# Mamba scan in a decoder kernel: rows of C broadcast by DMA from a DRAM buffer, products in two pairs of PSUM banks, the skip term on TensorE

### What is the reference?

```python
def _layernorm(x, axis=-1, eps=1e-05):
    m = jnp.mean(x, axis=axis, keepdims=True)
    v = jnp.var(x, axis=axis, keepdims=True)
    return (x - m) / jnp.sqrt(v + eps)

# D_INNER = 256, D_STATE = 16, DT_RANK = 8; x is (32, 128, 128)
def _mamba(x, in_w, conv_w, conv_b, xproj_w, dt_w, dt_b, A_log, D, out_w):
    xz = jnp.einsum('bld,ed->ble', x, in_w)
    u, z = jnp.split(xz, 2, axis=-1)
    ...
    u = jax.nn.silu(jnp.swapaxes(u_c, 1, 2))          # u_c: causal convolution of u, 4 taps
    x_dbl = jnp.einsum('bld,ed->ble', u, xproj_w)
    dt = jax.nn.softplus(jnp.einsum('blr,dr->bld', x_dbl[..., :DT_RANK], dt_w) + dt_b)
    Bm = x_dbl[..., DT_RANK:DT_RANK + D_STATE]
    Cm = x_dbl[..., DT_RANK + D_STATE:]
    A = -jnp.exp(A_log)
    dA = jnp.exp(dt[..., None] * A)
    dBu = dt[..., None] * Bm[:, :, None, :] * u[..., None]

    def step(h, ins):
        dA_t, dBu_t, C_t = ins
        h = dA_t * h + dBu_t
        y = jnp.einsum('bdn,bn->bd', h, C_t)
        return (h, y)
    ...
    y = jnp.swapaxes(ys, 0, 1) + u * D
    y = y * jax.nn.silu(z)
    return jnp.einsum('bld,ed->ble', y, out_w)
```

### What was edited?

Three things change. The rows of C no longer go through TensorE and ScalarE: the 16 rows are copied as float32 with the rows of dt into `frow`, written to a DRAM buffer `crow`, and SyncE starts for each state a transfer that broadcasts one row to the 128 partitions of `cs`. `pdb` takes the bank of `pc` and has two pairs of banks, and the product of a state has no wait for the scan before it. The skip term `u * D` is a matmul with a diagonal matrix that opens the accumulation in `py`; the sum is then copied to `y1` by ScalarE at the fifth state, and GpSimd gates it at the sixth.

```diff
--- before.py
+++ after.py
@@ -29,6 +29,7 @@
 LN_STEPS = 10
 
 DI, NS, DR, TAPS = 256, 16, 8, 4
+FP_ROWS = 3 * 2 * NS
 CH = DI // 128
 PAD = TAPS - 1
 
@@ -248,7 +249,7 @@
 
 def mamba_weights(nc, ctx, w):
     W = Weights(nc, ctx, "mw_")
-    NROW = 3 * 2 * NS + DR
+    NROW = FP_ROWS + DR + NS
 
     def both(name, shape):
 
@@ -270,7 +271,7 @@
         W.part(W.outw[:, d], w[p + "out_wT"])
     W.gamma = W.tile("gamma", [128, 1], w["gamma"])
     W.beta = W.tile("beta", [128, 1], w["beta"])
-    W.sel32 = W.tile("sel32", [96, 2 * NS], w["sel32"])
+    W.sel32 = W.tile("sel32", [96, NS], w["sel32"])
     return W
 
 
@@ -294,7 +295,7 @@
         wtap = A.sb("wtap", [128, 2, TAPS, DI])
         aexp = A.sb("aexp", [128, 2, CH, NS])
         aneg = A.sb("aneg", [128, 2, CH, NS])
-        sel = A.sb("sel", [96, 2 * NS, 128], BF16)
+        sel = A.sb("sel", [96, NS, 128], BF16)
 
         ve = A.sb("ve", [128, NB])
         r1sq = A.sb("r1sq", [128, NB])
@@ -304,6 +305,7 @@
         r1p = A.sb("r1p", [128, NB])
         mr1 = A.sb("mr1", [128, NB])
         nmean, mr12 = A.sb("nmean", [128, NB]), A.sb("mr12", [128, NB])
+        skip = A.sb("skip", [128, 2, CH, 128])
 
         xh = A.sb("xh", [128, GS, D])
         xnT = A.sb("xnT", [128, 2, GS, T + 2 * PAD])
@@ -312,7 +314,7 @@
         zs = [A.sb(f"zs{d}", [128, CH, GT]) for d in range(2)]
         bcrow = [A.sb(f"bcrow{d}", [96, GT], BF16) for d in range(2)]
         rest = A.sb("rest", [96, GT])
-        dtrow = A.sb("dtrow", [128, GT])
+        frow = [A.sb(f"frow{d}", [128, GT]) for d in range(2)]
         pre = A.sb("pre", [128, CH, GT])
         soft = A.sb("soft", [128, CH, GT])
         relu = A.sb("relu", [128, CH, GT])
@@ -327,24 +329,26 @@
         y1 = A.sb("y1", [128, CH, GT])
         ys = A.sb("ys", [128, CH, GT])
 
-        pdb = A.ps("pdb", [128, 3, GT])
-        pc = A.ps("pc", [128, GT])
+        crow_d = [nc.dram_tensor(f"crow{d}", [NROW - FP_ROWS - DR, GT], F32).ap() for d in range(2)]
+        pdb = A.ps("pdb", [128, 4, GT])
         py = A.ps("py", [128, CH, GT])
         pm = [A.ps(f"pm{k}", [128, GT]) for k in range(2)]
 
         names = """prep stats rstd xh_ready xres_ready lnT_mm lnT_ready z_mm z_raw u_mm us_ready zs_ready
-            row_mm row_hi row_rest row_mid row_low row_ready dtrow_ready dt_mm dt_abs dt_relu dt_soft dt_ready
-            du_ready b_mm c_mm c_ready da_ready db_ready h_ready hc_ready y_mm y1_ready ys_ready o_mm
+            row_mm row_hi row_rest row_mid row_low row_ready frow_ready dt_mm dt_abs dt_relu dt_soft dt_ready
+            du_ready skip_ready b_mm da_ready db_ready h_ready hc_ready y_mm y1_ready ys_ready o_mm
             x_ready seg_zero aexp_ready""".split()
         s = {n: A.sem(n) for n in names}
+        crow_out = [A.sem(f"crow_out{d}") for d in range(2)]
+        c_in = [A.sem(f"c_in{k}") for k in range(BUF)]
+
+        def c_count(u, n):
+
+            return 16 * (NS // BUF * u + n // BUF + 1)
 
         def row_bank(n):
 
             return 2 * (n % 2)
-
-        def place(n, c):
-
-            return c if n % 2 == 0 else 1 - c
 
         with nc.Block() as block:
 
@@ -373,11 +377,30 @@
                 group(NG - 2, 0)
                 group(NG - 1, 1, last=True)
 
+            @block.sync
+            def _(sp):
+                def front(g, d, at=None):
+                    pass
+
+                def scan(g, d, nxt):
+
+                    u = 2 * g + d
+                    sp.wait_ge(crow_out[d], 16 * (g + 1))
+                    for n in range(NS):
+                        N = NS * u + n
+                        if due(N + 1 - BUF):
+                            sp.wait_ge(s["hc_ready"], N + 1 - BUF)
+                        sp.dma_start(cs[n % BUF][:, :], crow_d[d][n].partition_broadcast(128)
+                                     ).then_inc(c_in[n % BUF], 16)
+
+                drive(sp, front, scan, [0])
+
             @block.tensor
             def _(pe):
                 mm, tr = nc.tensor.matmul, nc.tensor.transpose
                 pe.wait_ge(W.loaded, W.all())
                 pe.wait_ge(s["prep"], 2)
+                pe.wait_ge(s["skip_ready"], 2 * CH)
 
                 def front(g, d, at=None):
                     u = 2 * g + d
@@ -410,14 +433,14 @@
                         ins.then_inc(s["row_mm"], 1)
                     if at in (None, 10):
 
-                        pe.wait_ge(s["dtrow_ready"], u + 1)
+                        pe.wait_ge(s["frow_ready"], u + 1)
                         if due(u - 1):
                             pe.wait_ge(s["x_ready"], u - 1)
                         for c in range(CH):
                             if c == 1:
                                 pe.wait_ge(s["row_rest"], u + 1)
-                            mm(pm[c][:, :], W.dtw[96:96 + DR, d, c * 128:(c + 1) * 128],
-                               dtrow[96:96 + DR, :], start=True, stop=True).then_inc(s["dt_mm"], 1)
+                            mm(pm[c][:, :], W.dtw[FP_ROWS:FP_ROWS + DR, d, c * 128:(c + 1) * 128],
+                               frow[d][FP_ROWS:FP_ROWS + DR, :], start=True, stop=True).then_inc(s["dt_mm"], 1)
                     if at in (None, 12):
 
                         rhs = xnT[:, par[0], :, PAD:PAD + T]
@@ -438,20 +461,19 @@
                         pe.wait_ge(s["h_ready"], N - 1)
                     mm(pdb[:, row_bank(n), :], sel[:, n, :], bcrow[d][:, :],
                        start=True, stop=True).then_inc(s["b_mm"], 1)
-                    if due(N):
-                        pe.wait_ge(s["c_ready"], N)
-                    mm(pc[:, :], sel[:, NS + n, :], bcrow[d][:, :],
-                       start=True, stop=True).then_inc(s["c_mm"], 1)
-
-                def add_state(u, n):
+
+                def add_state(u, n, d):
 
                     pe.wait_ge(s["hc_ready"], NS * u + n + 1)
                     if n == 0:
+                        pe.wait_ge(s["us_ready"], CH * (u + 1))
                         if due(CH * u):
                             pe.wait_ge(s["y1_ready"], CH * u)
+                        for c in range(CH):
+                            mm(py[:, c, :], skip[:, d, c, :], us[d][:, c, :], start=True, stop=False)
                     for c in range(CH):
-                        ins = mm(py[:, c, :], S.ident[:, :], hc[n % BUF][:, place(n, c), :],
-                                 start=n == 0, stop=n == NS - 1)
+                        ins = mm(py[:, c, :], S.ident[:, :], hc[n % BUF][:, c, :],
+                                 start=False, stop=n == NS - 1)
                     ins.then_inc(s["y_mm"], 1)
 
                 def project_out(u, d, fronts):
@@ -483,14 +505,14 @@
                         if nxt:
                             nxt(n)
                         if n >= LAG:
-                            add_state(u, n - LAG)
+                            add_state(u, n - LAG, d)
                         elif not first:
-                            add_state(u - 1, NS + n - LAG)
+                            add_state(u - 1, NS + n - LAG, 1 - d)
                         if n == 8 and not first:
                             project_out(u - 1, 1 - d, nxt)
                     if not nxt:
                         for n in range(NS - LAG, NS):
-                            add_state(u, n)
+                            add_state(u, n, d)
                         project_out(u, d, nxt)
 
                 drive(pe, front, scan, par)
@@ -524,6 +546,14 @@
                         ins = A_(S.x[:, b, :], S.x[:, b, :], ACT.Identity, bias=mr1[:, b], scale=r1p[:, b])
                     ins.then_inc(s["xres_ready"], 1)
 
+                def sum_up(u, d):
+
+                    act.wait_ge(s["y_mm"], NS * (u + 1))
+                    if due(u):
+                        act.wait_ge(s["ys_ready"], u)
+                    for c in range(CH):
+                        A_(y1[:, c, :], py[:, c, :], ACT.Copy).then_inc(s["y1_ready"], 1)
+
                 def front(g, d, at=None):
                     u = 2 * g + d
                     if at is None:
@@ -546,11 +576,17 @@
                                bias=W.convb[:, d, c:c + 1]).then_inc(s["us_ready"], 1)
                     if at in (None, 8):
                         act.wait_ge(s["row_mm"], u + 1)
-                        if due(CH * u):
-                            act.wait_ge(s["dt_mm"], CH * u)
-                        A_(dtrow[96:96 + DR, :], pm[1][96:96 + DR, :], ACT.Copy).then_inc(s["dtrow_ready"], 1)
+                        if due(CH * (u - 1)):
+                            act.wait_ge(s["dt_mm"], CH * (u - 1))
                         if due(NS * (u - 1)):
-                            act.wait_ge(s["c_mm"], NS * (u - 1))
+                            act.wait_ge(s["hc_ready"], NS * (u - 1))
+                        if due(16 * g):
+                            act.wait_ge(crow_out[d], 16 * g)
+                        A_(frow[d][FP_ROWS:NROW, :], pm[1][FP_ROWS:NROW, :], ACT.Copy).then_inc(s["frow_ready"], 1)
```

(44 more changed lines are left out.)

### What did one profiled run look like?

How to read it: one execution, slowest core, us unless ns; L and a number is a source line. 1 busy time by engine, 2 the same in 40 slices (tenths; PEclk the granted TensorE clock), 3 DMA queues, 4 the chain that set the end, 5 groups by cost and what they waited for, 6 DMA issues and landing times. The chain is left out here.

```text
span 2782.4 us, 46621 instructions
## 1 busy us (share of the span) xinstructions
PE 2415.8 (87%) x14880; PEld 1576.7 (57%) x14880; DVE 2111.5 (76%) x3021; ACT 1491.9 (54%) x2699; POOL 1192.6 (43%) x868
## 2 busy tenths in 40 slices
PE   2788888877888886999599998799999989978997
PEld 1333333333333332777488886566666767757776
DVE  2999999999999997777455555688888857764555
ACT  3767677777777663566322222566666656642010
POOL 4676766666677665333200001355555432231000
PEclk9899999999999998899699999899999989988999
DMA  3000000000000000100000000000000010000000
GB/s 85 1 0 1 1 0 1 0 1 0 0 0 1 0 0 24 43 11 11 21 1 1 0 0 6 1 1 0 0 0 0 0 50 11 11 3 0 12 8 12
DMA packets 35413, 22.17 MB, mean 8 GB/s; under 512 B 22710, under 2 KB 34016, under 8 KB 34800
## 3 DMA queue, kind: packets, MB, share of 16 engines
q1 hardware_dynamic: 35312, 20.98, 2.9%
HBM read 18.87 MB, written 2.10 MB: 8 GB/s over the span
## 5 line engine op out<-in xcount | busy, mean ns | idle before, releaser
L796 POOL TENSOR_TENSOR m_hc<-m_h,m_cs 128x1024 f32<-128x1024 f32 x256 | 603.1, 2359 | 316.3 <-DVE m_h L715 315.0
L715 DVE TENSOR_TENSOR_SCAN m_h<-m_da,m_pdb 128x1024 f32<-128x1024 f32 x256 | 585.1, 2286 | 24.5 <-DVE m_pdb L670 5.5
L453 PE MATMUL m_py<-m_hc,ident 128*128 128x512 f32 x1024 | 511.6, 624 | 8.2 <-DVE m_y L679 6.1
L609 ACT ACTIVATE m_da<-m_dt,m_aneg 128x508 f32<-128x508 f32 x512 | 338.2, 710 | 13.6 <-POOL m_dt L765 10.5
L670 DVE TENSOR_TENSOR m_pdb<-m_du,m_pdb 128x1024 f32<-128x1024 f32 x256 | 314.8, 1230 | 39.5 <-POOL m_du L772 11.4
L453 PEld LDWEIGHTS m_py<-m_hc,ident 128*128 128x128 f32 x1024 | 199.8, 199 | 232.5 <-issue 184.5
L624 ACT ACTIVATE m_cs<-m_pc 128x512 f32<-128x512 f32 x256 | 150.8, 589 | 247.6 <-PE m_pc L443 247.5
L439 PE MATMUL m_pdb<-m_bcrow,m_sel 96*128 96x512 bf16 x256 | 102.4, 400 | 146.8 <-DVE m_h L715 145.3
L1403 ACT ACTIVATE c_act_of<-c_pg 128x512 f32<-128x512 f32 x144 | 86.3, 599 | 236.0 <-PE c_pg L212 236.0
L1049 ACT ACTIVATE x_prT<-x_pt 77x512 f32<-77x512 f32 x256 | 137.8, 586 | 134.1 <-PE x_pt L951 133.7
L1771 POOL TENSOR_TENSOR d_pr<-d_pr,d_rden 128x512 f32<-128x512 f32 x128 | 133.1, 1040 | 177.1 <-DVE d_rden L1702 177.1
(11 more groups left out here) (261 smaller groups left out, 5487.7 us busy)
## 6 DMA issues: line engine op xcount, KB each, us to landing
cw_gu<-in_C_gu SPq DMA_DIRECT2D x1, 2304.0 KB
x<-in_x SPq DMA_DIRECT2D x8, 256.0 KB, 5.1
fw_w<-in_F_w SPq DMA_DIRECT2D x1, 2048.0 KB
out_x<-x SPq DMA_DIRECT2D x8, 256.0 KB, 2.3
bm_mrow<-in_B_mrow SPq DMA_DIRECT2D x1, 1232.0 KB, 6.2
x_ctxT<-in_B_ctxT SPq DMA_DIRECT2D x32, 38.5 KB, 1.8
x_mask<-in_B_mrow SPq DMA_DIRECT2D x32, 38.5 KB, 2.8
x_ctxT<-in_E_ctxT SPq DMA_DIRECT2D x32, 38.5 KB, 1.8
```

The costliest lines, as they stand in the source:

```text
L453: ins = mm(py[:, c, :], S.ident[:, :], hc[n % BUF][:, place(n, c), :], start=n == 0, stop=n == NS - 1)
L609: A_(dst, src, ACT.Exp, scale=aneg[:, d, c, n:n + 1]).then_inc(s["da_ready"], 1)
L715: V.tensor_tensor_scan(h[n % BUF][:, way], da[n % BUF][:, d:d + CH * GT][:, way], pdb[:, b:b + 2, :].rearrange("p c t -> p (c t)")[:, way] ...
L796: P.tensor_tensor(hc[n % BUF][:, :, :], h[n % BUF][:, :].rearrange("p (c t) -> p c t", c=CH), bc(cs[n % BUF][:, :], 1, CH), ALU.mult).then ...
```

### How fast was the old version?

| | before |
|---|---|
| median of 3 runs | 2780.08 us (2778.74 to 2786.33) |
| profiled execution | 2784.18 us, span 2782.4 us |
| PE (TensorE matmul) busy | 2415.8 us, 87% |
| DVE (VectorE) busy | 2111.5 us, 76% |
| ACT (ScalarE) busy | 1491.9 us, 54% |
| POOL (GpSimd) busy | 1192.6 us, 43% |
| DVE scans, L715 | x256, 585.1 us, 2286 ns each |
| ACT copies of C, L624 | x256, 150.8 us, 589 ns each |

### Did it help?

The edit saved 2.6% of the run time.

| | before | changed |
|---|---|---|
| median | 2783.2 us (4 runs, 2778.74 to 2786.68) | 2709.47 us (4 runs, 2707.49 to 2712.97) |
| span of the profiled execution | 2782.4 us | 2709.6 us |
| first product to end of last scan (the scan stage) | 70.16 to 1089.48: 1019.3 us | 69.28 to 1018.90: 949.6 us |
| idle of VectorE before the products | 39.5 us | 11.4 us |
| copies of C by ScalarE | x256, 150.8 us | none |

The kernel is faster: ratio 0.9736, 95% interval 0.9719 to 0.9752. Of the 72.8 us between the two spans, 69.7 lie in the scan stage, 0.9 before it and 2.2 behind it. The 2.2 us say nothing of the change: the stretch behind the stage took between 1685.5 and 1692.9 us in the six kernels profiled here, and the two ends of that range have the same instructions there (the kernel before, and the one with both the wait and the skip sum put back).

The account below looks back on a forecast made before the run. VectorE, alternating product and scan almost without other idle time, was taken to limit the Mamba stage. 2780 - 48 (overlap) - 17 (skip sum) + 2 (TensorE's matmuls) = 2717 us, 2703 to 2742 us 8 times in 10.

Parts of the forecast that it names:

- The overlap: Mamba stage, VectorE: each product, no longer waiting for the scan's end, starts 0.19 us sooner; 255 x 0.19 = 48 us.
- other case: Product can't overlap the scan's tail; only the 0.10 us gap goes, saving 26 + 17 us: 2739 us.
- The skip sum: Moved from VectorE to TensorE and ScalarE: product to scan falls from 2.46 to 1.32 us, 1.14 in 15 units, 17 us.
- The allowance of 2 us: TensorE gains two matmuls in each unit at the fourth state, where it is busiest; 2 us added for that.
- Product to scan stays 1.32 us: Mamba stage, VectorE: the scan still waits for its product, so product start to scan start keeps its 1.32 us.
- The broadcasts stay hidden: C's 256 KB broadcasts have 11.6 us to land with four buffers; a 1232 KB one took 6.2 us.
- The feared case: Broadcasts of 6.2 us each, one behind another, pace the stage: 640 us added, 3420 us; slower in any way 0.05.

### Why was the prediction right?

The main cause of the measured gain, 2783.2 to 2709.5 us, is that the product of a state no longer waits for the scan before it on the same engine. With that one wait put back into the changed kernel it takes 2760.2 us: 50.7 us of the 73.7 hang on it.

- **What bounds the stage.** The prediction had VectorE as the limit of the Mamba scan, with only short gaps between its product and its scan. It is: with the 256 matmuls and 256 ScalarE copies for C gone, but the wait and the skip sum kept on VectorE, the scan stage took 1019.4 us against 1019.3 before, although ScalarE was busy 126 us less in the whole kernel.
- **The overlap, forecast at 0.19 us for each state, 48 us.** Before, the product started 0.10 us after the scan's end; afterwards 0.08 us before it. Over 255 intervals from scan to product the sum fell from 611.0 to 562.0 us, 49.0 us. The size was read in the old timeline from another pair that needed no wait (product and skip sum, 0.09 us of overlap). The smaller saving that the prediction kept as its other case, only the gap of 0.10 us, 2739 us, did not come. The Trainium skill, "VectorE: DVE Perf Modes", section "The DRAIN you can't avoid", says of a chain of eight VectorE copies that the semaphore after each costs nothing extra, and section "Rules for kernel authors" asks to minimize the count of chained operations and not their semaphores. By these nothing would have been gained here; the measurement decides, and between a scan and a product a wait costs 0.18 to 0.19 us. The first section also says that a next operation that isn't held starts earlier, and the trace agrees: by 0.08 us.
- **The skip sum, forecast at 1.14 us in 15 units, 17 us.** With this sum alone put back on VectorE the kernel took 2725.1 us, 15.6 us more, with a scan stage longer by 17.7 us; in the changed kernel the 15 intervals that had held it are 17.3 us shorter. It costs less than its 1.40 us because it overlaps the product before it by 0.09 us and the scan behind it by 0.08 us, where product and scan alone leave a gap of 0.09 us; the prediction had that in its size, as it took it from start to start.
- **The allowance of 2 us for TensorE's added matmuls** was not needed: no wait of VectorE for the spread row of B appears in the stage afterwards (1.3 us before). Its reason, that the fourth state of a unit is TensorE's busiest, was read a little wrong: in four units looked at before the change, TensorE was busy 90% of the fourth state and all of the third, fifth, sixth and ninth.
- **"Product to scan stays 1.32 us"** missed by a little: with the wait gone, the product reads 1206 ns in place of 1230 and the scan starts 1.29 to 1.30 us after it, 5.7 us over 210 intervals. With the wait put back both numbers are the old ones, so this belongs to the wait; why the product reads shorter is open. The stage thus saved 49.0 + 17.3 + 5.7 + 0.8 us, less 3.1 for a subtraction that became longer: 69.7 us, where 48 + 17 - 2 = 63 were forecast. That is why the time ended below the forecast of 2717 us. The forecast also started from 2780, the median of three runs of the kernel before, where four gave 2783.2; what the medians save beyond the stage (73.7 against 69.7 us) is no more than the runs of one kernel differ.
- **The broadcasts stay hidden.** The prediction gave each broadcast of a row of C 11.6 us to land, against 6.2 us for a transfer almost five times as large. They landed in 3.1 us (3.9 at most), GpSimd never waited for one in the stage, and without 252 of the 256 the kernel took 2710.3 us, the same within the runs' spread. The feared case, broadcasts that pace the stage at 6.2 us each, was far off.

The way of C is thus no gain in itself. Its worth is that it empties the PSUM bank that held the spread row of C: four banks of `pdb`, two of `py` and two of `pm` make eight, as did three, one, two and two before. A kernel with two bank pairs and C still spread by TensorE wasn't tried, so no run shows whether TensorE and ScalarE with all their old work would have kept up with the shorter period.

### What carries over to other kernels?

Where one engine alternates two operations and is the limit, look for a wait of that engine on its own last instruction: if it is there only because a buffer is reused, a second buffer is worth the gap that the wait leaves plus the overlap that it forbids, and a pair without a wait elsewhere in the same timeline shows how large that is. Work taken off engines that wait for the limiting one anyway gains nothing by itself, but the memory that it frees may. Before a broadcast by matmul and copy is replaced by a transfer, compare the time to landing with the buffers' lead, here 3.1 us against 11.6 us.

### What did the runs show that was not expected?

The subtraction on VectorE with two inputs in SBUF, only 32 partitions wide, takes 1.61 us before and 1.82 us afterwards, but 683 ns in the first unit, when GpSimd is not yet multiplying. First the kernel before, GpSimd's product and VectorE's subtraction, then the changed kernel:

```profile
495.53 2.35 POOL L796 TENSOR_TENSOR m_hc<-m_h,m_cs 128x1024 f32<-128x1024 f32 x1 [1.37 <-DVE m_h L715]
...
496.82 1.60 DVE L659 TENSOR_TENSOR m_rest<-m_rest,m_bcrow 32x512 f32<-32x512 f32 x1
```

```profile
226.91 2.35 POOL L822 TENSOR_TENSOR m_hc<-m_h,m_cs 128x1024 f32<-128x1024 f32 x1 [1.15 <-DVE m_h L742]
...
227.99 1.82 DVE L699 TENSOR_TENSOR m_rest<-m_rest,m_bcrow 32x512 f32<-32x512 f32 x1
```

GpSimd's product ends at 497.88 and at 229.26; the subtraction ends at 498.42 and at 229.81, 0.54 and 0.55 us later. It looks as if it stood still until GpSimd was done: its length follows how early it starts within GpSimd's instruction, and not the broadcasts, without which it took 1.82 us too, nor the way of C: with C broadcast by DMA and only the product's wait put back it took 1.61 us. The product and the scan, with one input in PSUM, show no such effect. That agrees with the Trainium skill, "SBUF — State Buffer", section "Who interferes with whom": a VectorE instruction with two SBUF inputs contends with a GpSimd instruction that reads SBUF, because its second input comes through the read interface that both share; the shared ports are locked to one at a time, and the order of issue decides who blocks. The overlap lets the subtraction start earlier against GpSimd's product, and so gives 3.1 us back. No run separates the port from another cause of the standstill.
